# Multiplying mask and count on VectorE for a fifth of the columns in the first half of each ranked row

**Trace summary.** One profiled execution on the slowest core, in us unless ns is written; L12 is line 12 of the kernel. 1 busy time (PEld: TensorE's weight loads), 2 busy tenths in 40 slices (PEclk: granted clock), 3 DMA queues, 4 the chain that ended last, 5 costly groups with the idle time before them and its releaser, 6 DMA issues.

```text
span 671.1 us, 17812 instructions
## 1 busy us (share of the span) xinstructions
PE 656.4 (98%) x7541; PEld 392.6 (59%) x7541; DVE 463.7 (69%) x500; ACT 369.6 (55%) x517; POOL 24.3 (4%) x59
## 2 busy tenths in 40 slices
PE   8999999999999999799999999999999999999996
PEld 5665555555555455577765555666566666555566
DVE  5989999999999998423336562863624615668885
ACT  2465656566665566766667676231411412577773
POOL 2001000000001000000000000000000000000000
PEclk9999999999999999999999999999999999999999
DMA  8999999999999999889999999999999997735502
GB/s 363 424 422 419 419 421 417 391 416 416 407 428 397 428 391 425 319 314 380 379 381 356 374 377 385 415 401 381 404 418 410 409 401 322 297 105 203 181 2 79
DMA packets 32834, 239.53 MB, mean 357 GB/s; under 512 B 3344, under 2 KB 3728, under 8 KB 12176
## 3 DMA queue, kind: packets, MB, share of 16 engines
q1 hardware_dynamic: 29328, 225.67, 84.1%
q10 hardware_dynamic: 3456, 13.11, 4.8%
HBM read 224.35 MB, written 14.42 MB: 356 GB/s over the span
## 4 chain that ended last, share of the span: by engine, by line
PE 91%; DVE 4%; ACT 2%; issue 1%; POOL 0%; ACTq 0%; DVEq 0%; POOLq 0%
PE psum L717 25%; PE psum L544 23%; PE psum L671 16%; PE psum L578 8%; PE psum L737 5%; PE psum L742 5%; PE psum L575 4%; PE psum L685 2%; DVE halves L1030 1%; DVE halves L1018 1%; DVE halves L1132 1%; ACT w_bytes L843 1%; PE psum L638 1%; PE psum L524 1%; PE psum L649 0%
## 5 line engine op out<-in xcount | busy, mean ns | idle before, releaser
L717 PE MATMUL psum<-adj,t 128*64 128x256 f32 x1600 | 207.4, 379 | 1.1 <-ACT t L872 1.1
L843 ACT ACTIVATE w_bytes<-psum,odd 128x512 f32 (+1 forms) x200 | 129.7, 685 | 89.6 <-PE psum L578 88.0
L544 PE MATMUL psum<-adj,e_now 128*64 128x512 f32 x640 | 170.8, 593 | 0.1
L717 PEld LDWEIGHTS psum<-adj,t 128*64 128x64 f32 x1600 | 115.9, 137 | 58.9 <-issue 1.8
L1030 DVE TENSOR_TENSOR_SCAN halves<-halves 128x1280 bf16<-128x1280 bf16 x48 | 137.0, 2854 | 1.7
L1140 DVE TENSOR_SCALAR halves<-adj 128x2560 bf16<-128x2560 f32 x32 | 47.6, 1493 | 74.5 <-DMA adj<-adj_cols 64.2
L671 PE MATMUL psum<-halves,hi_mid 128*64 128x512 bf16 x720 | 90.2, 380 | 1.8 <-DVE halves L1132 1.6
L575 PEld LDWEIGHTS psum<-minus_ident,halves 128*64 128x64 bf16 x960 | 57.9, 110 | 21.9 <-issue 17.9
L578 PEld LDWEIGHTS psum<-big_ident,halves 128*64 128x64 bf16 x960 | 56.3, 110 | 23.0 <-issue 22.3
L575 PE MATMUL psum<-minus_ident,halves 128*64 128x128 bf16 x960 | 65.4, 219 | 0.2 <-DVE halves L1030 0.2
L578 PE MATMUL psum<-big_ident,halves 128*64 128x128 bf16 x960 | 65.5, 219 | 0.0
(11 more groups left out here) (104 smaller groups left out, 610.4 us busy)
## 6 DMA issues: line engine op xcount, KB each, us to landing
adj<-adj_cols SPq DMA_DIRECT2D x80, 1280.0 KB, 8.2
adj<-adj_rows SPq DMA_DIRECT2D x64, 1280.0 KB, 9.3
t<-adj_rows SPq DMA_DIRECT2D x16, 1280.0 KB, 9.7
adj<-w_spill SPq DMA_DIRECT2D x8, 1280.0 KB, 6.0
w_spill<-hi_mid ACTq DMA_DIRECT2D x8, 640.0 KB, 8.3
w_spill<-stage ACTq DMA_DIRECT2D x8, 640.0 KB, 8.6
adj<-row_spill SPq DMA_DIRECT2D x2, 1280.0 KB, 7.3
row_spill<-stage ACTq DMA_DIRECT2D x4, 320.0 KB, 8.7
```

The source lines that it names most:

```text
L544: last = nc.tensor.matmul(bank(c // 2)[low_row:low_row + D, :], e_now[:, r, :], a_slot(j % A_RING)[:, k * CHUNK:(k + 1) * CHUNK], start=fi ...
L717: last = nc.tensor.matmul(h_of(s)[upper * D:(upper + 1) * D, :], t[:, block, :], adj[:, tile % RING, at + c0:at + c1], start=block == 0, s ...
L843: nc.scalar.activation(to, bank(turn_bank(i, n, last_tile)), ACT.Relu, bias=odd[:, int(SINGLE[half]):int(SINGLE[half]) + 1])\
```

**Timings so far.**

| what | before |
| --- | --- |
| median of 3 runs | 674.4 us (671.18 to 675.65) |
| the profiled execution's own time | 673.04 us |
| its span | 671.1 us |
| TensorE busy | 656.4 us (98%) |
| VectorE busy | 463.7 us (69%) |
| ScalarE busy | 369.6 us (55%) |
| granted TensorE clock | 0.998 |
| row stage, 79 to 110 us: TensorE busy of 31 us | 30.87 us |
| row stage, 79 to 110 us: VectorE busy of 31 us | 29.24 us |
| row stage, 79 to 110 us: ScalarE busy of 31 us | 18.80 us |
| row stage, 79 to 110 us: share of the DMA engines, rate | 1.00, 420 GB/s |

**Task.**

```python
# layer 0: h = adj @ (adj.T @ e), layer norm, residual; then layer 1:
support = x @ weight
mask = (adj != 0)
rank = cumsum(mask, axis=1)              # adj is 5120 x 5120, float32
deg = rank[:, -1:]
k = minimum(deg, 100)
pos = rank - (deg - k)
w = mask * where(pos > 0, 0.5 ** (k - pos), 0)
out = w @ support + bias                 # then a layer norm
```

**Change tried.** For the first turn of a first half (its first 4 x 64 = 256 columns of each fold, a fifth of 1280) VectorE multiplies mask and count in place after the scan, as it does for all of a second half; TensorE turns these four blocks with the one product per block, and ScalarE takes the bias of that form. The count of a first half is signalled after the multiplication in place of after the scan, and the semaphore of the scans now counts both halves.

```diff
+MADE = TURNED * D
+def made(half, n):
+    return SINGLE[half] or n == 0
...
-                    if not SINGLE[half]:
+                    if not made(half, n):
                         for lo, hi in COLUMNS:
                             nc.tensor.matmul(to[lo:hi, :], halves[:, SCAN_0 + cols:SCAN_0 + cols + D],
                                              minus_ident[:, :], start=True, stop=False)
                     for upper, (lo, hi) in enumerate(COLUMNS):
                         last = nc.tensor.matmul(to[lo:hi, :], two[:, upper, cols:cols + D],
-                                                (minus_ident if SINGLE[half] else big_ident)[:, :],
-                                                start=SINGLE[half], stop=True)
+                                                (minus_ident if made(half, n) else big_ident)[:, :],
+                                                start=made(half, n), stop=True)
...
-                nc.scalar.activation(to, bank(...), ACT.Relu, bias=odd[:, int(SINGLE[half]):int(SINGLE[half]) + 1])\
+                nc.scalar.activation(to, bank(...), ACT.Relu, bias=odd[:, int(made(half, n)):int(made(half, n)) + 1])\
...
                 if not SINGLE[half]:
-                    scanned.then_inc(row_counts, 1)
+                    scanned.then_inc(row_scans, 1)
+                    dve.wait_ge(row_scans, 2 * SCANNED * body + 2 * i + 1)
+                    nc.vector.tensor_tensor(two[:, :, 0:MADE], two[:, :, 0:MADE],
+                                            scan[:, 0:MADE].unsqueeze(1).to_broadcast([P, 2, MADE]), ALU.mult)\
+                        .then_inc(row_counts, 1)
                     return
                 scanned.then_inc(row_scans, 1)
-                dve.wait_ge(row_scans, SCANNED * body + i + 1)
+                dve.wait_ge(row_scans, 2 * SCANNED * body + 2 * i + 2)
```

More of the change, by code:

```diff
@@ L842, in write_row_byte @@
                         act.wait_ge(row_spilled[m % 4], 16 * ((m - 2 * SPILL_ROW) // 4))
-                nc.scalar.activation(to, bank(turn_bank(i, n, last_tile)), ACT.Relu, bias=odd[:, int(SINGLE[half]):int(SINGLE[half]) + 1])\
+                nc.scalar.activation(to, bank(turn_bank(i, n, last_tile)), ACT.Relu, bias=odd[:, int(made(half, n)):int(made(half, n)) + 1])\
                     .then_inc(row_bytes, 1)
```

**Forecast.** VectorE was to become the row stage's limit (31.65 us a body, TensorE 31.2 us), leaving 0.2 of the 0.66 us saved: 8 x 0.2 = 1.6 us, about 1 us kept, so 673.5 us, range 669.5 to 678.

**Outcome.** Change in run time: +0.39%.

The changed kernel takes 677.47 us in the median (22 runs, 674.62 to 680.24), the kernel before 674.96 us (22 runs). The ratio is 1.0039, with a 95% interval of 1.0022 to 1.0055: about 2.6 us slower. The profiled spans are 674.3 us and 671.1 us, at the same granted clock of 0.998. TensorE is busy 651.9 us instead of 656.4 us, VectorE 474.5 us instead of 463.7 us. So the products went, the multiplications came, and the sum is a loss.

What follows compares the result with a forecast made beforehand.

Steps and rivals of the forecast that it cites:

- The removed products: Row stage, TensorE: four concurrent pairs fewer per ranked row save 0.22 us a row, 0.66 us a body, 5.3 us over 24 rows.
- The added multiplication: Row stage, VectorE: one 512-element multiplication per ranked row costs 0.45 us with fixed part and scan wait, 1.35 us a body.
- VectorE's work of 31.65 us a body: Row stage: with the multiplications VectorE needs 31.65 us a body against TensorE's 31.2 us, so VectorE becomes the limit.
- the 1.57 us of each body in which VectorE was idle: Row stage before the change: three ranked rows take VectorE 30.30 us of the 31.87 us body, leaving about 1.57 us free.
- TensorE alone sets the time before: Row stage before the change: TensorE sets the 31.87 us loop body of five row blocks, with VectorE close behind.
- part of the gain is lost again: Row stage: first-half products wait for the multiplication, VectorE's next-but-one tile for those products; of 1.6 us about 1 us stays.
- The way to a slower kernel: Row stage: a 0.7 us multiplication makes VectorE need 32.4 us a body; kernel about 4 us later, near 679 us.

**Why the prediction was wrong.**

The main cause: the row stage is paced by loops of waits between VectorE and TensorE, and two of the three added multiplications of a body lie on one, with only one of the three savings. From the end of the middle row's first-half turns VectorE makes four tiles in a row, and TensorE then goes on to those turns again. The change puts 2 x 0.47 = 0.94 us into it and takes one first turn, 0.22 us, out. About 0.15 us of this only used up slack that the loop had before. The loop body went from 31.87 to 32.47 us, and the kernel from 674.96 to 677.47 us. That it is this loop and not the amount of work was shown by giving the multiplication to some rows only: in the first and third row alone the body was 32.70 us, longer than with all three, and the kernel slower than before by a ratio of 1.0059 (1.0036 to 1.0082); in the middle row alone the body was 31.65 us, shorter than before, and the time not to be told from before (0.9994, 0.9969 to 1.0018).

Point by point:

- The removed products, 0.22 us a row, were right: the body with the middle row alone is shorter by just that.
- The added multiplication, estimated at 0.45 us with its gaps, was right: it takes 0.43 us and costs 0.47 us.
- VectorE's work of 31.65 us a body was right (3 x 10.57 = 31.71 us). The step that failed is the one from there: that the 1.57 us of each body in which VectorE was idle were free for any new work, so that the body would be the larger of the two engines' sums. The idle time was one wait of 1.45 us, at one place, for one event on TensorE. Work behind that wait and ahead of the next hand-over delays the hand-over; only work ahead of the wait, after the last hand-over that TensorE waits for, is free. Of the three multiplications one stands there, that of the middle row; the other two lengthened the body by 0.60 us, and VectorE still waited 0.62 us in each.
- That TensorE alone sets the time before was nearly right, and wrong where it counted. TensorE was 98% busy, yet it waited about 0.29 us in a body for VectorE's second tile of the third row. With five turns placed earlier and nothing else changed the body fell from 31.87 to 31.55 us.
- That part of the gain is lost again, because VectorE's next tile but one waits for the turns and these wait for the multiplication, was the right kind of mechanism. It was given 0.6 us for the whole kernel without following the loop round, and it was worth more than the whole gain. The turns that wait are also others than forecast: from 60 to 250 us those of second halves waited 11 times, 6.8 us in total, for VectorE's large product, while a single wait of 0.3 us, of a weight load, is put down to the small multiplication.
- The way to a slower kernel was a multiplication of 0.7 us that fills VectorE. The loss came with one of 0.47 us and a VectorE that still waits. That 677.47 us lies in the stated range of 669.5 to 678 us is luck: the forecast was about 1 us faster, and no step of it makes the kernel slower at 0.47 us.

With the whole change kept and the middle row's first-half turns put at three places in place of five, the ratio to the kernel before was 0.9986 (0.9960 to 1.0011) and the body 31.81 us: the loss comes from where the waits lie. The change as such still gains nothing then, since VectorE's work is what is left, and the kernel before with the same placement stands at 0.9978 (0.9954 to 1.0002).

The Trainium skill, in Perfetto Trace Analysis, section Identifying the Most-Contended Engine, advises to optimize first the engine with the highest occupancy, and warns that the busy share of matmuls does not show how near TensorE is to its limit. By busy share that engine was TensorE, at 98%, and moving work from it to VectorE made the kernel slower, so the measurement limits the advice: an occupancy does not show on which loop the work lies. The Trainium skill, in Perfetto Trace Analysis, section Optimization Strategy, says that a gap that repeats on the engine that should be saturated can mean too little room for the next tile, such as too few buffers. The trace agrees in so far as the 1.45 us that repeat on VectorE end when the tile two before has been turned; another buffer was not tried.

**What to carry to other kernels.**

When two engines hand tiles to each other in a fixed order, write down each closed chain (engine A from this wait to that hand-over, engine B from there back to the event that ended the wait) and add the change to each chain before comparing the engines' sums. Idle time can be used only by work that stands ahead of the wait and behind the last hand-over that the other engine waits for; look in the timeline for where the wait is, not only for how long. If a change to the work is neutral in the sums and slower on the chip, moving the event that the wait depends on is the cheap thing to try.

**What the runs showed of the hardware.**

GpSimd's small copies became longer without any change to them: its 59 instructions, 40 of them copies, took 24.3 us before, 34.9 us after, and 52.0 us in the kernel before with its turns closed up. GpSimd's timeline after the change shows how:

```profile
122.15 1.45 POOL L508 COPY e_now<-hi_mid 128x64 f32 x1 [4.93 <-PE psum L552]
128.56 1.19 POOL L508 COPY e_now<-hi_mid 128x64 f32 x1 [4.97 <-PE psum L552]
134.43 0.24 POOL L508 COPY e_now<-hi_mid 128x64 f32 x1 [4.67 <-PE psum L552]
```

The first ends at 123.60 us, 0.10 us after the VectorE multiplication that had begun at 122.01 us; the second at 129.75 us, 0.08 us after the mask that ran from 128.18 us for 1.49 us; the third falls into VectorE's wait ahead of 134.73 us and takes 0.24 us. So a copy that starts during a VectorE instruction ends with it. From 60 to 240 us this holds for every such copy in this trace, in that of the kernel before and in that of the kernel before with its turns closed up: it ends 0.02 to 0.11 us after the mask, scan or multiplication during which it began. The Trainium skill, in SBUF — State Buffer, section Who interferes with whom, says that the two engines share one pair of ports, that in VectorE's two-port modes the first to come holds it for its whole instruction and the other is blocked, and that a VectorE instruction with both inputs in SBUF contends with GpSimd's reads. The trace agrees that the copies are held; through which port is not seen in it. No cost is seen here: from 60 to 250 us no wait of TensorE or VectorE was put down to GpSimd.
